# A two-layer graph-attention kernel on one core: reordering unit 0's splits and sums, v's low parts, and unit 16's loads

## The chip, the cores and the metric

One core of one Trainium2 chip runs the kernel. The metric is device time in microseconds (us), median of several runs. Engines: PE (TensorE, matmuls), DVE (VectorE), ACT (ScalarE), POOL (GpSimd) and SP (SyncE, which here only issues DMA). Each works through its own queue in order; they meet through semaphores.

## The reference

x is (128, 64, 768) fp32, adj (128, 64, 64) of zeros and ones. h starts as relu(layernorm(x)); two layers follow, each with its own weights, and x is added at the end:

```python
for l in range(2):
    m_left = einsum('bsh,oh->bso', h, W_left[l]); m_right = einsum('bsh,oh->bso', h, W_right[l])
    u_left = einsum('bih,bjh->bij', h, m_left) / temper      # and u_right with m_right
    u = u_left * adj_tri + u_left * diag_mask + u_right * swapaxes(adj_tri, 1, 2)
    e = exp(u) * adj
    attention = e / (sum(e, axis=2, keepdims=True) + 1e-10)
    h_lin = einsum('bsh,oh->bso', h, W_lin[l]) + b_lin[l]
    h = relu(layer_norm(matmul(attention, h_lin), ln_a[l], ln_b[l]))
return x + h
```

## The kernel before, in words

The 128 graphs go in groups of 8 (512 rows): 16 groups and two layers make 32 units, 0 to 15 for layer 0 and 16 to 31 for layer 1. All products run in fp16 as three passes over a high and a low part (high by high, high by low, low by high). A "split" is ACT's instruction for the high part (`hi`, `h_hi`, `m_high`, `v_high`) and then the subtraction for the low part on DVE (`lo`, `m_low`, `v_low`) or, for rows, on POOL (`h_lo`).

In a unit PE computes m in three jobs, each made of four blocks 11, 22, 12, 21, then v (h_lin) in two halves j of four blocks, and between them `scores(0..2)`, the softmax sums, and the `context` products of the unit before. Units 1 to 30 use a scheme of seven products for the four blocks (p1 to p7), which needs sums of weight blocks and of row pieces; unit 0 uses plain blocks (`m_block`, `v_block`), since its weights arrive while it runs. So unit 0 also splits and sums all weights of layer 0: nine chunks (two for each job of m, three for v). For a chunk, steps 0, 1 and B12 are splits of its blocks, `own_weight_sums` are four subtractions on DVE, and steps 2 and 3 (`weight_hi`, `weight_lo` with half 1) split the sums. `W_ORDER` is the order in which these splits are counted; PE and SP wait for positions in it.

What the steps of the change touch: `first_unit` of ACT and of DVE is an order written out by hand for unit 0; `unit` of ACT, DVE, POOL and SP the one for all others. `m_low(n, par, job, block)` (line 1188 in unit 0, 1194 later) must be done before `scores(job)` and before the next block that reuses its PSUM bank; `m_high(job, 11)` waits for the scores before. `v_block` in unit 0 begins with a bias matmul (line 1701) and `v_block(0, 22)` waits for `m_low(2, 12)`. In units 1 to 30, `v_u2` (line 1214) for j = 1 copies a product out of PSUM once v's low part (0, 21) is done, and PE's p5 waits for it; `V_ORDER` counts v's parts; line 1223 is `v_u4`, line 1250 `v_c21`. `context(i)` waits for `c_center(i - 1)` (line 1355). In a unit POOL also multiplies the mask (`tri_mask`, line 685) and takes the square root of the variances (`c_pow`, line 681). SP issues every DMA: rows, transposes of row pieces into `hop`, stores, and, around units 15 and 16, layer 1's weights that were split beforehand (`load_weights(0..2)` for m, two loads of 1344 KB each, `load_weights(3)` for v, two of 2016 KB). A row piece's ring slot is free again when its transpose has landed, and ACT's `h_hi` waits for that.

Of the kernel before, what the change touches and what calls it, by code (L numbers as in the profile page):

```python
# [48 lines left out]
def build(nc, x, adj_rows, adj_pairs, w_chunks, w_next, b_lin, ln_a, ln_b, out):  # L49
# [13 lines left out]
    with ExitStack() as ctx:  # L63
# [290 lines left out]
        V_ORDER = ((0, 11), (0, 22), (0, 12), (1, 11), (0, 21), (1, 22), (1, 12), (1, 21))  # L354

        LAST_V_ORDER = tuple((j, c) for j in range(2) for c in (11, 12, 21, 22))
        M_ORDER = (11, 22, 12, 21)

        def v_count(n, j, c):
            return 8 * n + (LAST_V_ORDER if n == UNITS - 1 else V_ORDER).index((j, c)) + 1  # L360

# [55 lines left out]
        def _(sp):  # L417
# [37 lines left out]
            def load_weights(job):  # L455
                parts = JOB_PARTS * (job + 1) if job < 3 else PARTS
                sp.wait_ge(s_part_out, 128 * parts)
                sp.wait_ge(s_p[4], 5 * (NGROUP - 1) + (job + 1 if job < 3 else 5))
                for s, home in enumerate((w_hi, w_lo) if job < 3 else (wv_hi, wv_lo)):
                    if job < 3:  # L460
                        sp.dma_start(home[:, job].rearrange("p w k c -> p (w k c)"),
                                     next_m[job, s].rearrange("p w f -> p (w f)")).then_inc(s_home[job], 16)
                    else:
                        sp.dma_start(home[:].rearrange("p w k c -> p (w k c)"),
                                     next_v[s].rearrange("p w f -> p (w f)")).then_inc(s_home[job], 16)
# [62 lines left out]
            def unit(n, layer, par):  # L528
# [33 lines left out]
                if has_next(n):  # L562
# [53 lines left out]
                if ends:  # L616
                    load_weights(2)
# [22 lines left out]
        def _(pool):  # L640
# [47 lines left out]
            def unit(n, layer, par):  # L688
                before, nl, r = has_before(n), next_layer(n, layer), 2 * (n + 1)
                prep = has_next(n)  # L690
                sums = prep and not is_plain(n + 1)
                place["pair"] = 0
                if not is_plain(n):
                    tri_mask(n)
# [63 lines left out]
        def _(act):  # L758
# [147 lines left out]
            def first_unit(n, par, nl, r):  # L906
# [13 lines left out]
                h_hi(r, A21)  # L920
                weight_hi(2, 1)
                m_high(n, par, 0, 21)
# [19 lines left out]
                bias_hi(n)  # L942
                relu(r + 1, 0, nl)
                relu(r + 1, 1, nl)
                weight_hi(5, 1)
                h_hi(r + 1, A11)
                m_high(n, par, 2, 22)
                h_hi(r + 1, A12)
# [4 lines left out]
                weight_hi(6, 1)  # L953
# [3 lines left out]
                h_hi(r + 1, S3)  # L957
                softmax(n)
# [4 lines left out]
                bank_v_high(n, par, 0, 21)  # L963
                weight_hi(7, 1)
                bank_v_high(n, par, 1, 22)
# [3 lines left out]
            def unit(n, layer, par):  # L969
# [19 lines left out]
                if is_unit(n, 1):  # L989
                    weight_hi(8, 1)  # L990
# [14 lines left out]
                u2(n, par, 1)  # L1005
                if sums:
# [52 lines left out]
                v_high(n, 1, 11)  # L1059
                if sums:  # L1060
                    h_hi(r + 1, S1)
                v_high(n, 0, 21)
                if sums:
# [25 lines left out]
        def _(dve):  # L1089
# [293 lines left out]
            def first_unit(n, par, r):  # L1383
# [34 lines left out]
                own_weight_sums(5)  # L1418
# [15 lines left out]
                bank_v_low(n, par, 0, 12)  # L1434
# [3 lines left out]
                bank_v_low(n, par, 0, 21)  # L1438
                weight_lo(7, 1)
                bank_v_low(n, par, 1, 22)  # L1440
# [3 lines left out]
            def unit(n, layer, par):  # L1444
# [23 lines left out]
                if is_unit(n, 1):  # L1468
                    c_stats(n - 1, 0)
                    c_center(n - 1, 0)  # L1470
                    own_weight_sums(8)
# [6 lines left out]
                if is_unit(n, 1):  # L1478
                    weight_lo(8, 1)
# [19 lines left out]
                m_low(n, par, 0, 21)  # L1499
                if before:  # L1500
# [8 lines left out]
                m_low(n, par, 1, 22)  # L1509
                if before:  # L1510
# [78 lines left out]
            lo(0, 0)  # L1589
# [477 lines left out]
```

## Time and profile before

| | |
|---|---|
| median of 3 runs | 2328.35 us (2328.33 to 2331.72) |
| profiled execution, own time | 2327.21 us |
| its span, first to last instruction | 2325.5 us |
| mean granted clock of PE | 0.997 of full speed |
| PE / DVE / ACT / POOL busy | 98% / 77% / 40% / 40% |

Times in the views are microseconds from the span's start in the one profiled execution. Unit 0 runs until about 107 us, unit 1 until about 179, unit 16 from about 1170; a unit takes some 70 us. A releaser in brackets is what ended the idle time in front of an instruction.

### The profile page before, as it was taken

The page shows a single profiled execution, that of the slowest core. Times are in us where ns is not written, and L with a number is a line of the kernel's source. Part 1 is how long each engine was busy: PE and PEld are TensorE (multiplying, and loading weights), DVE is VectorE, ACT ScalarE, POOL GpSimd, SP SyncE. Part 2 cuts the span into 40 slices and gives each one's busy share as a digit, 9 for nine tenths or more (in the row PEclk, how much of TensorE's full clock was granted, in tenths as well). Part 3 has the DMA queues.
Part 4 walks back from the last instruction along what each step waited for, and adds up shares of the span by engine and source line. Part 5 has one row for each costly group of instructions (what it writes and reads, how often), then busy time and mean ns, then how long its engine had stood idle before and what let it go on. Part 6 is the DMA issues. An engine that isn't in the chain of part 4 may idle for free.

```text
span 2325.5 us, 53682 instructions
## 1 busy us (share of the span) xinstructions
PE 2275.5 (98%) x21674; PEld 1809.0 (78%) x21674; DVE 1789.0 (77%) x3373; ACT 928.3 (40%) x1754; POOL 931.9 (40%) x983
## 2 busy tenths in 40 slices
PE   7899999999999999999999999999999999999998
PEld 6678777788777887777877778877778877778875
DVE  8877888778788888887667677787677777777777
ACT  6344343443443443443433434334333333343332
POOL 3344443444434534434434344344344343343420
PEclk9999999999999999999999999999999999999999
DMA  7334544454445445445585455544554545445531
GB/s 224 82 86 118 116 118 113 112 119 127 102 113 133 102 123 127 108 110 130 160 257 122 104 120 120 130 119 110 117 123 117 130 106 112 131 110 127 128 98 62
DMA packets 493352, 282.91 MB, mean 122 GB/s; under 512 B 413744, under 2 KB 442288, under 8 KB 492080
## 3 DMA queue, kind: packets, MB, share of 16 engines
q1 hardware_dynamic: 493104, 279.48, 48.3%
q8 instruction: 171, 2.80, 0.5%
q14 instruction: 77, 0.63, 0.1%
HBM read 117.57 MB, written 62.72 MB: 78 GB/s over the span
## 4 chain that ended last, share of the span: by engine, by line
PE 85%; DVE 8%; issue 3%; ACT 2%; DMA 1%; POOL 1%; DVEq 0%; ACTq 0%; SPq 0%
PE ps_a L1652 10%; PE ps_a L1648 10%; PE ps_a L1650 10%; PE ps_b L1652 5%; PE ps_b L1648 5%; PE ps_b L1650 5%; PE ps_a L1662 4%; PE ps_a L1666 4%; PE ps_a L1664 4%; PE ps_d L1652 2%; PE ps_d L1648 2%; PE ps_d L1650 2%; PE ps_s L1865 2%; PE ps_b L1664 2%; PE ps_b L1662 2%
## 5 line engine op out<-in xcount | busy, mean ns | idle before, releaser
L657 POOL TENSOR_TENSOR ring<-xr,ring 128x384 f16<-128x384 f32 x496 | 498.4, 1020 | 709.0 <-ACT ring L804 709.0
L1648 PE MATMUL ps_a<-hop,w_hi 128*128 128x256 f16 x2232 | 608.5, 273 | 0.0
L1652 PE MATMUL ps_a<-hop,w_lo 128*128 128x256 f16 x2232 | 608.4, 273 | 0.0
L1650 PE MATMUL ps_a<-hop,w_hi 128*128 128x256 f16 x2232 | 608.4, 273 | 0.0
L1194 DVE TENSOR_TENSOR m_lo<-stage,m_hi 128x512 f16<-128x512 f32 x279 | 216.1, 775 | 141.4 <-ACT m_hi L852 141.4
L852 ACT ACTIVATE m_hi<-stage 128x512 f16<-128x512 f32 x279 | 174.9, 627 | 374.1 <-DVE stage L1182 217.2
L1648 PE MATMUL ps_b<-hop,w_hi 128*128 128x256 f16 x1116 | 304.2, 273 | 1.1 <-DVE stage L1176 1.1
L1652 PE MATMUL ps_b<-hop,w_lo 128*128 128x256 f16 x1116 | 304.2, 273 | 0.0
L1650 PE MATMUL ps_b<-hop,w_hi 128*128 128x256 f16 x1116 | 304.2, 273 | 0.0
L804 ACT ACTIVATE ring<-xr 128x384 f16<-128x384 f32 x496 | 250.7, 512 | 84.1 <-DMA hop<-ring 68.9
L1648 PEld LDWEIGHTS ps_a<-hop,w_hi 128*128 128x128 f16 x2232 | 218.5, 98 | 36.1
L1650 PEld LDWEIGHTS ps_a<-hop,w_hi 128*128 128x128 f16 x2232 | 218.5, 98 | 36.0
L1662 PE MATMUL ps_a<-wv_hi,hop 128*128 128x384 f16 x720 | 235.0, 326 | 5.8 <-DVE stage L1214 5.0
L1652 PEld LDWEIGHTS ps_a<-hop,w_lo 128*128 128x128 f16 x2232 | 218.4, 98 | 25.4
L1664 PE MATMUL ps_a<-wv_lo,hop 128*128 128x384 f16 x720 | 234.7, 326 | 0.0
L1666 PE MATMUL ps_a<-wv_hi,hop 128*128 128x384 f16 x720 | 234.7, 326 | 0.0
L685 POOL TENSOR_TENSOR mask<-mask,tri 128x512 f32<-128x512 f32 x32 | 40.8, 1276 | 379.7 <-DMA mask<-adj_rows 379.7
L1324 DVE BATCH_NORM_STATS2 c_bn<-ps_c 128x6 f32<-128x384 f32 x252 | 128.7, 552 | 43.3 <-PE ps_c L1884 42.5
L1865 PE MATMUL ps_s<-hop,m_hi 128*128 128x64 f16 x1536 | 146.9, 194 | 11.9 <-DVE m_lo L1188 8.5
L1368 DVE SCALAR_TENSOR_TENSOR z<-z,c_scale,b_bc 128x768 f32<-128x768 f32 x126 | 142.1, 1128 | 14.4 <-DVE c_scale L1365 0.5
L1865 PEld LDWEIGHTS ps_s<-hop,m_hi 128*128 128x128 f16 x1536 | 137.3, 99 | 19.0 <-DVE m_lo L1188 9.0
L1652 PE MATMUL ps_d<-hop,w_lo 128*128 128x256 f16 x558 | 152.1, 273 | 0.0
(345 smaller groups left out, 5304.4 us busy)
## 6 DMA issues: line engine op xcount, KB each, us to landing
h_rows<-z SPq DMA_DIRECT2D x64, 384.0 KB, 3.0
xr<-h_rows SPq DMA_DIRECT2D x64, 384.0 KB, 3.8
xr<-x_rows SPq DMA_DIRECT2D x62, 384.0 KB, 3.9
res<-x_rows SPq DMA_DIRECT2D x62, 384.0 KB, 4.0
out<-z SPq DMA_DIRECT2D x62, 384.0 KB, 2.9
mask<-adj_rows SPq DMA_DIRECT2D x32, 256.0 KB, 2.7
hop<-ring SPq DMA_TRANSPOSE x496, 2.8
next_m<-res SPq DMA_DIRECT2D x54, 128.0 KB, 2.1
```

Source lines behind the costliest of these rows:

```text
L657: nc.gpsimd.tensor_tensor(to[:, 1, :], piece_at(pair_rows(r), i), to[:, 0, :], ALU.subtract).then_inc(s_lo, 1)
L804: nc.scalar.activation(piece_ring(r, i)[:, 0, :], piece_at(pair_rows(r), i), ACT.Copy).then_inc(s_hi, 1)
L852: nc.scalar.activation(m_at(m_hi, c), m_part(stage[:, slot_of(c), :]), ACT.Copy).then_inc(s_m_hi, 1)
L1194: nc.vector.tensor_tensor(m_at(m_lo, c), m_part(stage[:, slot_of(c), :]), m_at(m_hi, c), ALU.subtract).then_inc(s_m_lo, 1)
L1368: nc.vector.scalar_tensor_tensor(rows_of(n, i), rows_of(n, i), c_scale[:, i:i + 1], b_bc[:], ALU.mult, ALU.add).then_inc(s_z2, 1)
L1648: nc.tensor.matmul(to, w_hi[:, i, w, k, at], h[:, k, :], start=(fresh and oo == 0 and k == 0), stop=False, skip_group_check=True)
L1650: nc.tensor.matmul(to, w_hi[:, i, w, k, at], h[:, HK + k, :], start=False, stop=False, skip_group_check=True)
L1652: ins = nc.tensor.matmul(to, w_lo[:, i, w, k, at], h[:, k, :], start=False, stop=(k == HK - 1), skip_group_check=True)
L1662: nc.tensor.matmul(to, h[:, k, at], wv_hi[:, w, k, :], start=(fresh and k == 0), stop=False, skip_group_check=True)
L1664: nc.tensor.matmul(to, h[:, k, at], wv_lo[:, w, k, :], start=False, stop=False, skip_group_check=True)
L1666: ins = nc.tensor.matmul(to, h[:, HK + k, at], wv_hi[:, w, k, :], start=False, stop=(k == HK - 1), skip_group_check=True)
L1865: nc.tensor.matmul(to, hi, h[:, o % HK, at], start=(o == 0 and blk == 0 and q == 0), stop=False, skip_group_check=True)
```

## The change

Unit 0: the low parts of m for job 0, block 21, job 1, blocks 11, 12 and 21, go ahead of weight sums and block splits on ACT and DVE; step 0 of chunks 4 to 8 goes ahead of the other steps; sums of chunks 4 and 5 come after the next rows' statistics, those of chunks 6 and 7 after a low part of v. The sums and splits of chunk 8 move back in unit 1, the sums behind `m_low(0, 21)`, which comes after the second context's centring, and the splits behind `m_low(1, 22)`. For units 1 to 30 `V_ORDER` puts (0, 21) ahead of (1, 11), so that `v_u2` for j = 1 comes before the low part (1, 11). At unit 16 the loads of job 2 go from the end of unit 15 to behind the next rows' load, the low half of v's weights goes behind four transposes, and `tri_mask` behind four row pieces. At the start two row pieces are split around chunk 1's weight. No arithmetic changes.

```diff
-        W_ORDER = (blocks_of((0, 1)) + blocks_of((2, 3)) + sums_of((0, 1)) + sums_of((2, 3)) + blocks_of((4, 5))
-                   + blocks_of((6, 7, 8)) + sums_of((4, 5)) + sums_of((6,)) + sums_of((7,)) + sums_of((8,)))
+        W_ORDER = (blocks_of((0, 1)) + blocks_of((2, 3)) + sums_of((0, 1)) + blocks_of((4, 5))[:2] + sums_of((2, 3))
+                   + blocks_of((4, 5))[2:] + blocks_of((6, 7, 8)) + sums_of((4, 5, 6, 7, 8)))
...
-        V_ORDER = ((0, 11), (0, 22), (0, 12), (1, 11), (0, 21), (1, 22), (1, 12), (1, 21))
+        V_ORDER = ((0, 11), (0, 22), (0, 12), (0, 21), (1, 11), (1, 22), (1, 12), (1, 21))
+        FIRST_V_ORDER = ((0, 11), (0, 22), (0, 12), (1, 11), (0, 21), (1, 22), (1, 12), (1, 21))
...
# SyncE, load_weights(3) issues wv_hi alone; in unit:
+            def load_low_weights():
+                sp.dma_start(wv_lo[:].rearrange("p w k c -> p (w k c)"),
+                             next_v[1].rearrange("p w f -> p (w f)")).then_inc(s_home[3], 16)
...
                     load_rows(n, nl, 0)
+                if begins:
+                    load_weights(2)
...
                         transpose(n, r, i)
+                if begins:
+                    load_low_weights()
...
-                if ends:
-                    load_weights(2)
# GpSimd, unit
-                if not is_plain(n):
+                if not is_plain(n) and not begins:
                     tri_mask(n)
...
                     h_lo(r, A22)
+                if begins:
+                    tri_mask(n)
# ScalarE, first_unit
-                weight_hi(2, 1)
                 m_high(n, par, 0, 21)
+                hi(4, 0)
+                hi(5, 0)
+                h_hi(r, A22)
+                weight_hi(2, 1)
+                m_high(n, par, 1, 11)
                 weight_hi(3, 1)
-                h_hi(r, A22)
-                m_high(n, par, 1, 11)
-                for step in (0, 1, B12):
+                for step in (1, B12):
                     hi(4, step)
                     hi(5, step)
+                m_high(n, par, 1, 22)
                 h_hi(r, S2)
-                m_high(n, par, 1, 22)
+                for c in (6, 7, 8):
+                    hi(c, 0)
+                m_high(n, par, 1, 12)
                 h_hi(r, S3)
-                for step in (0, 1, B12):
+                m_high(n, par, 1, 21)
+                for step in (1, B12):
                     for c in (6, 7, 8):
                         hi(c, step)
-                m_high(n, par, 1, 12)
                 h_hi(r, S1)
-                m_high(n, par, 1, 21)
+                bias_hi(n)
                 h_hi(r, S4)
-                weight_hi(4, 1)
...
# ScalarE, unit: unit 1's weight_hi(8, 1) from behind u4(0) to behind u2(1)
# VectorE, first_unit
                 weight_lo(1, 1)
+                m_low(n, par, 0, 21)
                 own_weight_sums(2)
                 own_weight_sums(3)
-                m_low(n, par, 0, 21)
+                lo(4, 0)
+                lo(5, 0)
+                m_low(n, par, 1, 11)
                 weight_lo(2, 1)
                 weight_lo(3, 1)
-                m_low(n, par, 1, 11)
-                for step in (0, 1, B12):
+                for step in (1, B12):
                     lo(4, step)
                     lo(5, step)
                 m_low(n, par, 1, 22)
-                for step in (0, 1, B12):
+                m_low(n, par, 1, 12)
+                for c in (6, 7, 8):
+                    lo(c, 0)
+                m_low(n, par, 1, 21)
+                for step in (1, B12):
                     for c in (6, 7, 8):
                         lo(c, step)
-                m_low(n, par, 1, 12)
-                own_weight_sums(4)
-                m_low(n, par, 1, 21)
+                bias_lo(n)
                 place["pair"] = 1
                 x_stats(r + 1, 0)
                 x_stats(r + 1, 1)
-                own_weight_sums(5)
                 m_low(n, par, 2, 11)
                 x_shift(r + 1, 0)
                 x_shift(r + 1, 1)
-                bias_lo(n)
+                own_weight_sums(4)
+                own_weight_sums(5)
+                m_low(n, par, 2, 22)
                 weight_lo(4, 1)
-                m_low(n, par, 2, 22)
                 weight_lo(5, 1)
                 m_low(n, par, 2, 12)
                 m_low(n, par, 2, 21)
+                bank_v_low(n, par, 0, 11)
                 own_weight_sums(6)
-                bank_v_low(n, par, 0, 11)
-                weight_lo(6, 1)
                 bank_v_low(n, par, 0, 22)
                 masked(n)
                 shifted(n)
+                weight_lo(6, 1)
                 bank_v_low(n, par, 0, 12)
...
# VectorE, unit
                 m_low(n, par, 0, 21)
+                if is_unit(n, 1):
+                    own_weight_sums(8)
...
                 m_low(n, par, 1, 22)
+                if is_unit(n, 1):
+                    weight_lo(8, 1)
...
                 v_c21(n, par, 0)
-                v_low(n, 1, 11)
                 v_low(n, 0, 21)
                 v_u2(n, par, 1)
+                v_low(n, 1, 11)
```

## Rows read from the trace of the kernel before

**Rows 1.** The page, busy time of each engine.
```profile
PE 2275.5 (98%) x21674; PEld 1809.0 (78%) x21674; DVE 1789.0 (77%) x3373; ACT 928.3 (40%) x1754; POOL 931.9 (40%) x983
```

**Rows 2.** Waits of PE: line, releaser, us in total, times, longest.
```profile
PE ps_s L1865 <- DVE m_lo L1188: 8.5, 2, 7.1
PE ps_a L1662 <- DVE stage L1214: 5.0, 9, 0.9
PE ps_c L1882 <- DVE z L1355: 3.8, 2, 2.7
PE ps_s L1865 <- DVE m_lo L1194: 3.3, 2, 2.9
...
PE ps_b L1648 <- DVE stage L1176: 1.1, 1, 1.1
PE ps_a L1701 <- DVE v_lo L1267: 1.1, 1, 1.1
```

**Rows 3.** Busy by stage in unit 0: PE, PEld, DVE, ACT, POOL, clock, DMA.
```profile
38.27:67.18 28.91, 21.16 (x228) 18.64 (x225) 28.60 (x37) 15.65 (x29) 14.46 (x10) 0.95 0.37 80
67.18:81.56 14.38, 13.64 (x138) 11.57 (x139) 12.60 (x25) 8.87 (x14) 4.74 (x5) 0.86 0.12 23
```

**Rows 4.** Timeline of DVE in unit 0: start, duration, instruction, idle before.
```profile
38.27 0.55 DVE L1127 TENSOR_TENSOR hop<-hop 128x384 f32<-128x384 f32 x1
...
67.18 0.68 DVE L1188 SCALAR_TENSOR_TENSOR m_lo<-ps_d,m_hi 128x512 f16<-128x512 f32 x1
...
77.87 0.69 DVE L1188 SCALAR_TENSOR_TENSOR m_lo<-ps_b,m_hi 128x512 f16<-128x512 f32 x1 [1.46 <-ACT m_hi L838]
...
81.56 0.68 DVE L1188 SCALAR_TENSOR_TENSOR m_lo<-ps_a,m_hi 128x512 f16<-128x512 f32 x1
...
82.86 1.24 DVE L1127 TENSOR_TENSOR z<-z 128x384 f32<-128x384 f32 x1
```

**Rows 5.** Timeline of PE in unit 0, first matmul of v's block (0,22).
```profile
82.30 0.34 PE L1701 MATMUL ps_a<-res,bias_ones 128*128 128x384 f16 x1 [0.37 <-DVE m_lo L1188]
```

**Rows 6.** Three stretches: columns as in rows 3, then GB/s.
```profile
68.00:75.00 7.00, 7.00 (x87) 6.42 (x88) 6.68 (x19) 3.67 (x6) 1.34 (x2) 0.77 0.01 2
1190.00:1195.00 5.00, 3.96 (x34) 3.02 (x32) 4.84 (x10) 0.00 (x0) 2.23 (x3) 1.00 0.98 410
1201.60:1204.60 3.00, 2.89 (x51) 2.84 (x52) 1.20 (x5) 0.68 (x2) 2.92 (x4) 0.53 0.69 198
```

**Rows 7.** Timeline of DVE in unit 1.
```profile
118.40 0.55 DVE L1127 TENSOR_TENSOR hop<-hop 128x384 f32<-128x384 f32 x1
...
123.37 1.82 DVE L1092 SCALAR_TENSOR_TENSOR wv_lo<-hop,wv_hi 128x768 f16<-128x768 f32 x2
...
149.71 0.69 DVE L1194 TENSOR_TENSOR m_lo<-stage,m_hi 128x512 f16<-128x512 f32 x1 [0.70 <-ACT m_hi L852]
```

**Rows 8.** Timeline of PE, first matmul of unit 1's second scores.
```profile
152.03 0.19 PE L1865 MATMUL ps_s<-hop,m_hi 128*128 128x64 f16 x1
```

**Rows 9.** Timeline of DVE in unit 3, v's sum.
```profile
316.18 2.49 DVE L1257 TENSOR_TENSOR v_lo<-stage,v_hi 128x384 f16<-128x384 f32 x2
318.71 0.56 DVE L1214 SCALAR_TENSOR_TENSOR stage<-ps_a,blin_bc 128x384 f32<-128x384 f32 x1
```

**Rows 10.** Timeline of ACT in the same place.
```profile
316.30 0.52 ACT L869 ACTIVATE v_hi<-stage 128x384 f16<-128x384 f32 x1 [0.22 <-DVE stage L1250]
```

**Rows 11.** Waits of DVE over the whole span, one row.
```profile
DVE stage L1223 <- PE ps_a L1666: 66.1, 59, 1.9
```

**Rows 12.** Timeline of ACT in unit 16.
```profile
1199.60 0.52 ACT L804 ACTIVATE ring<-xr 128x384 f16<-128x384 f32 x1 [9.80 <-DMA hop<-ring]
```

**Rows 13.** DMA issues around unit 16: count, KB each, us to landing.
```profile
wv_lo<-next_v SPq DMA_DIRECT2D x1, 2016.0 KB, 18.1
```

**Rows 14.** Timeline of POOL in unit 16.
```profile
1186.56 1.27 POOL L685 TENSOR_TENSOR mask<-mask,tri 128x512 f32<-128x512 f32 x1 [15.46 <-DMA mask<-adj_rows]
```

**Rows 15.** Timeline of DVE in unit 16, centring of the third context.
```profile
1205.63 1.02 DVE L1355 SCALAR_TENSOR_TENSOR z<-ps_c,c_mv,a_bc 128x768 f32<-128x768 f32 x1 [2.79 <-DMA h_rows<-z]
```

More of the change, by code:

```diff
@@ L359, in v_count @@
         def v_count(n, j, c):
-            return 8 * n + (LAST_V_ORDER if n == UNITS - 1 else V_ORDER).index((j, c)) + 1
+            order = FIRST_V_ORDER if n == 0 else LAST_V_ORDER if n == UNITS - 1 else V_ORDER
+            return 8 * n + order.index((j, c)) + 1
         def m_count(job, c):
@@ L458, in load_weights @@
                 sp.wait_ge(s_p[4], 5 * (NGROUP - 1) + (job + 1 if job < 3 else 5))
[L459 to L465, printed above, removed]
+                for s, home in enumerate((w_hi, w_lo) if job < 3 else ()):
+                    sp.dma_start(home[:, job].rearrange("p w k c -> p (w k c)"),
+                                 next_m[job, s].rearrange("p w f -> p (w f)")).then_inc(s_home[job], 16)
+                if job == 3:
+                    sp.dma_start(wv_hi[:].rearrange("p w k c -> p (w k c)"),
+                                 next_v[0].rearrange("p w f -> p (w f)")).then_inc(s_home[job], 16)
+            def load_low_weights():
+                sp.dma_start(wv_lo[:].rearrange("p w k c -> p (w k c)"),
+                             next_v[1].rearrange("p w f -> p (w f)")).then_inc(s_home[3], 16)
             def load_rows(n, layer, j):
@@ L691, in unit @@
                 sums = prep and not is_plain(n + 1)
+                begins = is_unit(n, NGROUP)
                 place["pair"] = 0
-                if not is_plain(n):
+                if not is_plain(n) and not begins:
                     tri_mask(n)
@@ L920, in first_unit @@
                 h_hi(r, A21)
+                m_high(n, par, 0, 21)
+                hi(4, 0)
+                hi(5, 0)
+                h_hi(r, A22)
                 weight_hi(2, 1)
-                m_high(n, par, 0, 21)
+                m_high(n, par, 1, 11)
                 weight_hi(3, 1)
-                h_hi(r, A22)
-                m_high(n, par, 1, 11)
-                for step in (0, 1, B12):
+                for step in (1, B12):
                     hi(4, step)
                     hi(5, step)
+                m_high(n, par, 1, 22)
                 h_hi(r, S2)
-                m_high(n, par, 1, 22)
+                for c in (6, 7, 8):
+                    hi(c, 0)
+                m_high(n, par, 1, 12)
                 h_hi(r, S3)
-                for step in (0, 1, B12):
+                m_high(n, par, 1, 21)
+                for step in (1, B12):
                     for c in (6, 7, 8):
                         hi(c, step)
-                m_high(n, par, 1, 12)
                 h_hi(r, S1)
-                m_high(n, par, 1, 21)
+                bias_hi(n)
                 h_hi(r, S4)
-                weight_hi(4, 1)
                 place["pair"] = 1
                 m_high(n, par, 2, 11)
-                bias_hi(n)
                 relu(r + 1, 0, nl)
                 relu(r + 1, 1, nl)
+                h_hi(r + 1, A11)
+                weight_hi(4, 1)
+                h_hi(r + 1, A12)
+                m_high(n, par, 2, 22)
                 weight_hi(5, 1)
-                h_hi(r + 1, A11)
-                m_high(n, par, 2, 22)
-                h_hi(r + 1, A12)
                 h_hi(r + 1, A21)
@@ L952, in first_unit @@
                 m_high(n, par, 2, 21)
-                weight_hi(6, 1)
                 bank_v_high(n, par, 0, 11)
@@ L957, in first_unit @@
                 h_hi(r + 1, S3)
+                weight_hi(6, 1)
                 softmax(n)
@@ L963, in first_unit @@
                 bank_v_high(n, par, 0, 21)
+                bank_v_high(n, par, 1, 22)
                 weight_hi(7, 1)
-                bank_v_high(n, par, 1, 22)
                 bank_v_high(n, par, 1, 12)
@@ L988, in unit @@
                 u4(n, par, 0)
-                if is_unit(n, 1):
-                    weight_hi(8, 1)
                 if prep:
@@ L1005, in unit @@
                 u2(n, par, 1)
+                if is_unit(n, 1):
+                    weight_hi(8, 1)
                 if sums:
@@ L1058, in unit @@
                 v_high(n, 0, 12)
-                v_high(n, 1, 11)
                 if sums:
@@ L1062, in unit @@
                 v_high(n, 0, 21)
+                v_high(n, 1, 11)
                 if sums:
@@ L1438, in first_unit @@
                 bank_v_low(n, par, 0, 21)
+                bank_v_low(n, par, 1, 22)
                 weight_lo(7, 1)
-                bank_v_low(n, par, 1, 22)
                 bank_v_low(n, par, 1, 12)
@@ L1470, in unit @@
                     c_center(n - 1, 0)
-                    own_weight_sums(8)
                 if stats:
@@ L1477, in unit @@
                     c_center(n - 1, 0)
-                if is_unit(n, 1):
-                    weight_lo(8, 1)
                 if stats:
@@ L1509, in unit @@
                 m_low(n, par, 1, 22)
+                if is_unit(n, 1):
+                    weight_lo(8, 1)
                 if before:
@@ L1589, in _ @@
             lo(0, 0)
+            first_lo(0, A12)
             place["pair"] = 1
@@ L1592, in _ @@
             lo(1, 0)
-            for i in (A12, A21):
-                for r in range(2):
-                    first_lo(r, i)
+            first_lo(1, A12)
+            for r in range(2):
+                first_lo(r, A21)
             lo(0, 1)
```

## Prediction

> **What bounds the kernel now.** I read the page's busy line first, then the waits of TensorE (PE), then the stages around each wait, then the queues behind them. PE is busy for 98% of the span [rows 1], so a new order can win little more than what PE idles, and what a low clock costs after an idle stretch. PE's waits [rows 2] sit in four places. In unit 0 the scores wait 8.5 us in two pieces, 7.1 and 1.4, for low parts of m (line 1188), and a bias matmul of v waits 1.1. In unit 1 a context waits 2.7 and a pass 1.1. In unit 16 scores wait 2.9 and a context 3.8 - 2.7 = 1.1. In units 1 to 30 products of v's sum wait 5.0 in all, nine times, at most 0.9. Together 8.5 + 1.1 + 2.7 + 1.1 + 2.9 + 1.1 + 5.0 = 22.4 us: 1% is the ceiling.
>
> Behind unit 0's wait stands VectorE (DVE): from 38.27 to 67.18 it is busy 28.60 of 28.91 us, from there to 81.56 12.60 of 14.38, and GpSimd (POOL) works 14.46 us beside the first stretch [rows 3]. A subtraction of 384 fp32 elements, both operands in SBUF, takes DVE 0.55 us at 38.27, and 1.24 at 82.86, where POOL adds rows [rows 4]. So DVE's queue, stretched by POOL, is what unit 0 runs by; PE's wait is only its visible end.
>
> **Unit 0.** Before, m_low(0,21) stands behind eight weight sums, and m_low(1,21), at 67.18 [rows 4], behind the splits of chunks 6 to 8 and the sums of chunk 4. The change puts each ahead of that work. The first wait, 1.4, goes. For the second, four sums and six half splits move behind it, ten instructions of 0.55 or more, so the scores of job 1 start 5 us or more sooner, and most of the 7.1 goes there.
>
> What is late next: v's block (0,22) waits for m_low(2,12), at 81.56 now [rows 4], and PE is 0.37 too early for it already [rows 5]. Ahead of m_low(2,12) the new order holds exactly the DVE instructions of the old (sums 2 to 5 and their splits, all splits of blocks, statistics, bias); they are only permuted. It can come sooner by DVE's idle time alone: 1.46 us for ScalarE's (ACT) m_hi, queued behind weight work [rows 4]; the new order has ACT there earlier. Against that I charge 0.3, an estimate, for the next rows' statistics, now asked for about when their load lands. Collisions with POOL I take as evened out, between two bounds: of the 14.46 us that POOL works beside the first stretch some may now fall beside DVE work that doesn't collide, a gain up to 3 by estimate; and POOL's last subtraction and four additions for the next rows, beside the 1.24 us rows after 81.56 now, can come to lie before m_low(2,12): 5 x (1.24 - 0.55) = 3.4 lost. So m_low(2,12) comes 1.5 - 0.3 = 1.2 sooner, and PE, up to 8.5 early by then, stands some 7 us in front of v's block (0,22) instead of in front of the scores.
>
> A 7.1 wait has a second price. After it the granted clock was 0.77 over the 7.00 us from 68.00 [rows 6], so part of them ran at the 1.2 GHz level: 7.00 x 0.23 = 1.6 us lost. Before, that loss was covered, as PE had to wait again at 82.30; the same stall now stands where nothing later covers it, and the 1.6 are paid. The 1.1 wait for v_lo(0,22) goes: chunk 6's split is moved behind it. The first pieces (half A12 split ahead of chunk 1's weight) save at most what SyncE's (SP's) issue order lets through, 0.1 by estimate. ACT's moves (bias, block splits) follow DVE's and are covered by DVE's full queue. Unit 0: 1.2 - 1.6 + 1.1 + 0.1 = 0.8 gained, between 0.8 - 3.4 = -2.6 and all its waits and the clock, 8.5 + 1.1 + 1.6 = 11.2.
>
> The Trainium skill, SBUF - State Buffer, section Who interferes with whom, says that a DVE instruction with two SBUF inputs and a GpSimd one that reads SBUF exclude each other for whole instructions. The trace agrees in kind (0.55 against 1.24). By that rule all row work laid beside such DVE work lengthens DVE's chain: it speaks against this reordering, and is rival 4 below.
>
> **Unit 1.** The sums of chunk 8 (four from 118.40 on, 2.2 us) and its two splits (1.82) leave the place before c22(0) [rows 7], 4.0 us in all, so both waits, 1.1 and 2.7, should go. But sums and splits now lie behind m_low(0,21) and m_low(1,22), still ahead of m_low(1,21), which ends at 149.71 + 0.69 = 150.40 [rows 7], and PE needs it at 152.03 [rows 8]. DVE waits little there, so I let that end stand: PE can come 152.03 - 150.40 = 1.6 sooner and then waits. In ACT's queue chunk 8's splits now wait for the sums, with m_high(1,11) and the copy u4 behind them, for which PE waits next; without POOL beside the sums there is room. Unit 1: 1.6 gained, between 0 (sums at 1.24 each hold ACT) and 3.8.
>
> **v's sum, units 1 to 30.** In a unit with a 0.9 wait DVE spends 2.49 us from 316.18 on the low parts (1,11) and (0,21), partly beside POOL, and v_u2 follows at 318.71 [rows 9]; ACT has the high part (0,21) at 316.30 + 0.52 = 316.82 [rows 10]. Now DVE idles some 0.6 for that high part, does one low part (0.55 to 1.24), then v_u2: at 317.4 to 318.1, 0.6 to 1.3 sooner. The idle 0.6 is covered by DVE's slack right behind it: line 1223 waits 66.1 us for PE in 59 times, 1.1 each [rows 11]. (1,11)'s low part, 1 us later, is next needed by the copy t1 after a whole pass. Of 5.0 I take 4.4, between 0 and 5.0.
>
> **Unit 16.** ACT stands 9.80 us for the landing of a transpose [rows 12], issued behind wv_lo's 2016 KB, which took 18.1 us to land [rows 13]. POOL stands 15.46 in front of tri_mask for the mask [rows 14], with a variance's root and the row pieces queued behind. The change puts wv_lo behind the four transposes, job 2's two 1344 KB loads behind the next rows' load, and tri_mask behind the row pieces. At 410 GB/s [rows 6] 2016 KB take 5.0 us: the transposes land that much sooner, and the 2.9 and the 1.1 go, with the clock after the first, 0.53 over 3.00 us [rows 6], 1.4: 5.4 in all. Late next: the context stores come to lie behind wv_lo. DVE waits for one at 1205.63 already [rows 15]; PE gets 5 us earlier, the store only some 3, by estimate, so PE waits about 2 at the third context. Unit 16: 3.4, between 2 and 5.4. The Trainium skill, DMA: Bandwidth & Descriptors, section Queues, rings and completion order, has each DMA engine take a queue's descriptors in ring order; the long landings agree.
>
> **Sum.** 0.8 + 1.6 + 4.4 + 3.4 = 10.2 us. The profiled execution took 2327.2, 1.7 more than its span, and 1.1 less than the median 2328.35. From it 2317.0 follows, from the median 2318.2, which I predict.
>
> **The rivals.** (1) The forecast, 2318.2, own range 2314 to 2322: 0.42. (2) Unit 0's chain itself gets shorter, as fewer of its instructions meet POOL: 3 us, the stall too short to lower the clock (1.6), unit 16 in full (2.0): 10.2 + 6.6 = 16.8, 2311.6; with every wait gone, 22.4 + 1.6 + 1.4 = 25.4, 2303. For it: POOL works half of the first stretch. Against it: POOL has the same work to do. 0.22. (3) v's sum is not sooner, since its low part waits for ACT: 10.2 - 4.4 = 5.8, 2322.6. For it: ACT ends the high part only at 316.82, and the old order fills that time. 0.14. (4) The five POOL instructions come to lie before m_low(2,12), and unit 1's sums meet POOL: 10.2 - 3.4 - 1.6 = 5.2, 2323.2. 0.12. (5) The change doesn't do what it says: later units hand the gains back, 2327 to 2329. 0.05. (6) Slower: the 0.6 us that DVE now idles in each of 30 units is not covered at line 1223: up to 18, less the 5.8 of the rest, 2340.6; it decides once more than 5.8 / 30 = 0.2 us a unit reach PE. Against it the mean slack of 1.1. 0.05.
>
> **How the numbers follow.** 0.2%, 4.7 us, is what a measurement of this kernel tells from no change: bounds 2323.7 and 2333.0. Faster: 0.42 + 0.22 + 0.10 of (3) + 0.07 of (4) = 0.81; same 0.04 + 0.05 + 0.05 = 0.14; slower 0.05. The range 2309 to 2325 leaves out the lower part of (2), (5) and (6), about 0.18.
>
> **What would show it.** Right: unit 0's scores of job 1 wait under 2 us, and 5 to 8 us with a low clock behind it stand before line 1701, v's block (0,22); unit 1's 2.7 and 1.1 are gone and 1 to 2 stand before its second scores; no waits for line 1214; unit 16's scores don't wait, its third context does, for z. Wrong: no stall before (0,22), waits for line 1214 that stay, or new ones in units 2 to 15.

## The result and the profile after

The changed kernel takes 2324.83 us (median of 16 runs, 2321.63 to 2326.76); the kernel before, run beside it, took 2328.4 (16 runs). The ratio is 0.998, 95% interval 0.9973 to 0.9987: faster by 3.6 us between the medians, where the prediction said 10.2. The interval leaves 1 out, though 3.6 is less than the 4.7 us that the prediction took for what a measurement tells from no change. The profiled execution has a span of 2325.0 us against 2325.5, and is the slowest of the 16.

PE's busy line has hardly moved [rows 1]:

```profile
PE 2276.0 (98%) x21674; PEld 1810.8 (78%) x21674; DVE 1781.0 (77%) x3373; ACT 926.6 (40%) x1754; POOL 917.3 (39%) x983
```

PE's waits after (line, releaser, us in total, times, longest; the kernel's start is left out):

```profile
PE ps_c L1903 <- DVE z L1370: 8.2, 3, 6.8
PE ps_a L1722 <- DVE m_lo L1203: 6.7, 1, 6.7
PE ps_s L1886 <- DVE m_lo L1209: 5.1, 3, 3.2
PE ps_s L1886 <- DVE m_lo L1203: 2.1, 1, 2.1
PE ps_b L1710 <- DVE b_bc L1107: 1.4, 1, 1.4
PE ps_a L1903 <- DVE v_lo L1282: 1.2, 1, 1.2
```

Against [rows 2] the nine waits of v's sum are gone altogether. Unit 0's 7.1 before the scores has become 6.7 before v's block (0,22) (line 1722, which was 1701), with 2.1 left before the scores and a new 1.4 for a split of the weights (line 1710): 10.2 in all, where line 1865's 8.5 and line 1701's 0.4 [rows 5] and 1.1 made 10.0 before. New are 6.8 before a context (line 1903) in unit 16 and 3.2 before scores (line 1886) in unit 1; of the 2.9 before unit 16's scores 1.7 is left.

A ledger says it better than the list of waits. In each unit I take the start of the matmul that sums the softmax, in the kernel before less in the changed one, from the two traces; the differences from unit to unit are what each stage won (+) or lost (-), in us:

| stage | predicted | changed kernel | its part alone |
|---|---|---|---|
| unit 0 | +0.8 | -0.3 | -0.2 |
| unit 1 | +1.6 | -2.6 | -2.3 |
| units 2 to 15 and 17 to 31 (v's sum) | +4.4 | +7.3 and +1.9 | +7.3 and +2.3 |
| unit 16 | +3.4 | -5.9 | -3.4 |

The last column is from the traces of experiments 1 to 4. So two terms clearly had the wrong sign, unit 0's came to about nothing, and one was too small by half.

The changed kernel's column adds up to 0.4, not to the 3.6 between the medians: the execution profiled before was 1.1 us faster than its median, the one after 1.9 slower. And an entry of one execution can differ where nothing was changed. Unit 1, whose part of the change is in none of experiments 1 to 3 and 5 to 7, comes out at 0.0 in the traces of 1, 2, 3 and 5, and at -1.6 in those of 6 and 7; unit 16, whose part is not in experiment 4, at -3.3 there. In unit 1 it is the clock: behind the same wait of 2.7 us it was 1.00 in the kernel before and 0.66 in experiment 6, in this order (columns: busy PE, PEld, DVE, ACT, POOL, then the granted clock, DMA share, GB/s):

```profile
130.80:135.80 5.00, 4.94 (x42) 4.02 (x42) 4.85 (x9) 1.15 (x2) 3.81 (x4) 1.00 0.75 146
130.80:135.80 5.00, 5.00 (x28) 3.48 (x29) 4.85 (x8) 1.15 (x3) 3.81 (x4) 0.66 0.74 144
```

**Unit 0.** DVE, then PE (timeline: start, duration, instruction, idle before):

```profile
62.08 0.68 DVE L1203 SCALAR_TENSOR_TENSOR m_lo<-ps_d,m_hi 128x512 f16<-128x512 f32 x1
...
72.97 1.15 DVE L1144 TENSOR_TENSOR v_lo<-v_lo 128x384 f32<-128x384 f32 x1
...
78.16 3.24 DVE L1107 SCALAR_TENSOR_TENSOR w_lo<-v_lo,w_hi 128x768 f16<-128x768 f32 x2
81.33 0.68 DVE L1203 SCALAR_TENSOR_TENSOR m_lo<-ps_a,m_hi 128x512 f16<-128x512 f32 x1
```

```profile
82.06 0.50 PE L1722 MATMUL ps_a<-res,bias_ones 128*128 128x384 f16 x1 [6.73 <-DVE m_lo L1203]
```

The low part for the scores of job 1 starts at 62.08, 5 us sooner than at 67.18 [rows 4], but m_low(2,12), at 81.33, only 0.2 sooner than at 81.56. DVE's idle time ahead of it did shrink by 1.2 us, as I had given: the 1.46 of [rows 4] is gone and 0.30 is new. But of the 24 weight sums ahead of it, which took 0.54 to 0.56 us each in the kernel before, five now lie beside GpSimd's row work, two of them at 72.97 and 74.75, and all 24 take 16.5 us instead of 13.3. The 39 weight splits ahead of it take 37.4 instead of 39.8. The pair at 78.16 is slow beside GpSimd's rows (3.24; an undisturbed pair took 1.82 [rows 7]), but it was as slow before (3.16). The balance, 0.7 lost, is most of the 1.0 that is missing.

**Unit 1.** DVE, then POOL:

```profile
132.24 1.35 DVE L1142 TENSOR_TENSOR hop<-hop 128x384 f32<-128x384 f32 x1
133.62 1.24 DVE L1144 TENSOR_TENSOR hop<-hop 128x384 f32<-128x384 f32 x1
134.89 1.24 DVE L1147 TENSOR_TENSOR hop<-hop 128x384 f32<-128x384 f32 x1
136.16 0.56 DVE L1149 TENSOR_TENSOR hop<-hop 128x384 f32<-128x384 f32 x1
...
143.06 3.26 DVE L1107 SCALAR_TENSOR_TENSOR wv_lo<-hop,wv_hi 128x768 f16<-128x768 f32 x2
...
152.52 0.69 DVE L1209 TENSOR_TENSOR m_lo<-stage,m_hi 128x512 f16<-128x512 f32 x1 [0.70 <-ACT m_hi L863]
```

```profile
131.72 1.45 POOL L674 TENSOR_TENSOR xr<-xr 128x384 f32<-128x384 f32 x1
133.13 1.31 POOL L678 TENSOR_TENSOR xr<-xr 128x384 f32<-128x384 f32 x1
134.52 1.19 POOL L682 TENSOR_TENSOR xr<-xr 128x384 f32<-128x384 f32 x1
...
142.91 2.59 POOL L665 TENSOR_TENSOR ring<-xr,ring 128x384 f16<-128x384 f32 x2 [3.17 <-ACT ring L815]
```

Three sums take 1.24 to 1.35 us beside POOL's additions, and the fourth 0.56 when POOL has ended. The splits take 3.26 beside POOL's subtractions, against 1.82 [rows 7]. The work moved here is 7.7 us long; where it came from it was 4.0. So m_low(1,21) starts at 152.52 instead of 149.71 [rows 7], and the second scores at 153.27 instead of 152.03 [rows 8].

**v's sum**, in unit 3, DVE:

```profile
319.25 0.56 DVE L1272 TENSOR_TENSOR v_lo<-stage,v_hi 128x384 f16<-128x384 f32 x1 [0.59 <-ACT v_hi L880]
319.85 0.56 DVE L1229 SCALAR_TENSOR_TENSOR stage<-ps_a,blin_bc 128x384 f32<-128x384 f32 x1
```

As predicted: DVE idles 0.59 for ACT's high part, does one low part in 0.56, then the sum. The two in 2.49 us of [rows 9] have become one. That one falls between two of POOL's subtractions:

```profile
318.10 0.91 POOL L665 TENSOR_TENSOR ring<-xr,ring 128x384 f16<-128x384 f32 x1 [1.21 <-ACT ring L815]
320.12 0.92 POOL L665 TENSOR_TENSOR ring<-xr,ring 128x384 f16<-128x384 f32 x1 [1.12 <-ACT ring L815]
```

**Unit 16.** SP's queue (start, time to issue), ACT, DVE and PE, and the issues in the stretch (KB each, median us to landing):

```profile
1183.92 11.75 SPq L495 DMA_TRANSPOSE hop<-ring  x4
1195.72 0.57 SPq L470 DMA_DIRECT2D wv_lo<-next_v  x1
1196.35 1.98 SPq L531 DMA_DIRECT2D h_rows<-z  x2
...
1192.86 0.52 ACT L815 ACTIVATE ring<-xr 128x384 f16<-128x384 f32 x1 [7.35 <-DMA hop<-ring]
...
1206.21 1.02 DVE L1370 SCALAR_TENSOR_TENSOR z<-ps_c,c_mv,a_bc 128x768 f32<-128x768 f32 x1 [10.11 <-DMA h_rows<-z]
...
1207.29 0.50 PE L1903 MATMUL ps_c<-v_hi,att_hi 128*128 128x384 f16 x1 [6.81 <-DVE z L1370]
```

```profile
wv_lo<-next_v SPq DMA_DIRECT2D x1, 2016.0 KB, 9.5
h_rows<-z SPq DMA_DIRECT2D x2, 384.0 KB, 10.1
```

The first two stores are issued right behind wv_lo's load and take 10.1 us to land; before, these two took 3.9. DVE, which writes z again only when the first store has landed, waits 10.11 us instead of 2.79 [rows 15], and PE waits 6.81 at the third context. The Trainium skill, DMA: Bandwidth & Descriptors, section Queues, rings and completion order, has descriptors of a queue consumed in ring order on each DMA engine; the trace agrees: 10.1 us against 3.9 for the same store.

In this trace each of the three long waits has a low clock behind it (columns as above):

```profile
82.00:86.00 4.00, 3.94 (x13) 1.89 (x14) 3.93 (x6) 0.52 (x1) 3.92 (x5) 0.53 0.76 227
153.20:158.20 5.00, 4.93 (x66) 4.21 (x67) 3.51 (x14) 1.23 (x2) 1.48 (x2) 0.66 0.51 170
1207.20:1212.20 5.00, 4.92 (x21) 3.03 (x22) 4.12 (x10) 1.94 (x4) 1.24 (x2) 0.50 0.01 1
```

So PE ran for all or a part of these stretches at the 1.2 GHz level. By estimate, 4.00 x 0.47 = 1.9 us in unit 0, 5.00 x 0.34 = 1.7 in unit 1, and 5.00 x 0.50 = 2.5 in unit 16 come on top of the waits. In unit 1 PE's waits grew from 3.9 to 4.6 us, and behind the old one the clock was 1.00: 0.7 + 1.7 = 2.4 of the 2.6 lost. In unit 16 they grew from 4.0 to 8.5, and the clock had cost 1.4 before [rows 6]: 4.5 + 2.5 - 1.4 = 5.6 of the 5.9.

### The profile page after: what moved, and what is told of

The parts are those of the page before. It is cut to its first block, busy times and chain, and to the rows that moved or that the text cites. A ratio compares the mean times of both kernels' runs of the same rounds, so it can differ in the third digit from the quotient of the medians.

```text
span 2325.0 us, 53682 instructions
## 1 busy us (share of the span) xinstructions
PE 2276.0 (98%) x21674; PEld 1810.8 (78%) x21674; DVE 1781.0 (77%) x3373; ACT 926.6 (40%) x1754; POOL 917.3 (39%) x983
## 4 chain that ended last, share of the span: by engine, by line
PE 92%; DVE 5%; DMA 2%; issue 1%; ACT 1%; POOL 1%; SPq 0%; DVEq 0%; ACTq 0%
PE ps_a L1669 10%; PE ps_a L1671 10%; PE ps_a L1673 10%; PE ps_b L1673 5%; PE ps_b L1669 5%; PE ps_a L1683 5%; PE ps_b L1671 5%; PE ps_a L1687 5%; PE ps_a L1685 5%; PE ps_d L1673 2%; PE ps_d L1671 2%; PE ps_d L1669 2%; PE ps_b L1683 2%; PE ps_b L1687 2%; PE ps_b L1685 2%; PE ps_s L1886 2%
## 5 line engine op out<-in xcount | busy, mean ns | idle before, releaser
L665 POOL TENSOR_TENSOR ring<-xr,ring 128x384 f16<-128x384 f32 x496 | 484.1, 989 | 736.9 <-ACT ring L815 736.8
L1370 DVE SCALAR_TENSOR_TENSOR z<-ps_c,c_mv,a_bc 128x768 f32<-128x768 f32 x125 | 127.3, 1018 | 40.6 <-DMA h_rows<-z 27.8
L1669 PE MATMUL ps_d<-hop,w_hi 128*128 128x256 f16 x558 | 152.1, 273 | 0.0
```

Source lines behind the costliest of these rows:

```text
L665: nc.gpsimd.tensor_tensor(to[:, 1, :], piece_at(pair_rows(r), i), to[:, 0, :], ALU.subtract).then_inc(s_lo, 1)
L1669: nc.tensor.matmul(to, w_hi[:, i, w, k, at], h[:, k, :], start=(fresh and oo == 0 and k == 0), stop=False, skip_group_check=True)
```

## Experiments

All times are medians; each ratio is to the kernel before in the same series. Traces are one execution each.

**1 to 4: each part alone on the kernel before.** The edits are the hunks of the change, taken apart:

```
p_v:    V_ORDER = (..., (0, 12), (0, 21), (1, 11), (1, 22), ...)   # and the v_high / v_low calls
p_u16:  load_weights(2), load_low_weights() and tri_mask(n) at their new places
p_u0:   W_ORDER, the calls of unit 0 and the first pieces
p_u1:   own_weight_sums(8), weight_hi(8, 1), weight_lo(8, 1) at their new places
```

v's order: 

> The kernel before with v's new order alone. The theory read from the trace of the changed kernel: v's sum is worth about 9 us (7.3 over units 2 to 15, 1.9 over units 17 to 31), 2319 us. The prediction's term: 4.4, never above the 5.0 of the waits, 2324. If the gain in those units was only unit 1's lateness being caught up: near 0.

Measured: 2318.41 us against 2330.61, ratio 0.995 (0.9937 to 0.9964). By the medians v's sum is worth 12.2 us, more than the whole prediction.

Unit 16: 

> The kernel before with unit 16's loads and mask alone. The theory read from the trace of the changed kernel: the stores behind the low half of v's weights land late, the third context waits some 7 us with a low clock behind it, and 4 to 6 us are lost, 2333. The prediction's term: 3.4 gained, 2325.

Measured: 2335.45, ratio 1.0019 (1.0009 to 1.0029): a loss. Its trace has the same wait, 6.5 us at the third context.

Unit 0: 

> The kernel before with unit 0's order alone, unit 1 left as it was. The theory, which the prediction shares: the stall moves from the scores to v's block (0,22), whose low part of m comes no sooner; within 1 us of before. The rival, by which unit 0's stall is a matter of its queue's order alone: most of the 8.5 us gained, 2320.

Measured: 2331.18, ratio 1.0005 (0.9997 to 1.0014): nothing that can be told from no change. The stall stands before v's block (0,22) with 6.7 us.

Unit 1: 

> The kernel before with chunk 8's sums and splits moved later in unit 1 alone. The theory read from the trace of the changed kernel: the sums meet GpSimd's additions, the low part of m for the second scores comes late, and 1 to 3 us are lost, 2330. The prediction's term: 1.6 gained, 2327. If the loss in unit 1 came only from unit 0's new order (its work handed down): near the 1.6 gained as well.

Measured: 2333.51, ratio 1.0009 (1.0000 to 1.0018). The sums again take 1.35, 1.24 and 1.24 us, and the second scores wait 3.19, with unit 0's order as it was: the wait is not handed down by unit 0. The interval of the time touches no change.

The four differences from 1 add up to -0.17%, 4.0 us gained; the whole change measured -0.2%. Each has an interval of some 0.1% to either side; within that the parts don't hide each other.

**5: is it the order of v's low parts, or GpSimd beside them?** Here v's order stays, and one of ACT's row pieces moves, so that POOL's subtraction starts later:

```
                 v_high(n, 1, 11)
-                if sums:
-                    h_hi(r + 1, S1)
                 v_high(n, 0, 21)
+                if sums:
+                    h_hi(r + 1, S1)
```

> The kernel before, v's order as it was, with ScalarE's row piece S1 put behind the high part (0,21), so that GpSimd's subtraction of that row comes about 1 us later, behind VectorE's two low parts. The theory, by which v's sum was late because these two low parts (2.49 or 1.74 us) meet GpSimd's subtractions: the pair takes some 1.1 us in every unit, the waits for line 1214 go, and 8 to 12 us are won, 2317 to 2322. The rival, by which only the order of the low parts counts (one low part less ahead of the sum): under 2 us won.

Measured: 2319.82 against 2327.56, ratio 0.9969 (0.9958 to 0.998). DVE in unit 3, at the place of [rows 9]:

```profile
316.34 1.23 DVE L1257 TENSOR_TENSOR v_lo<-stage,v_hi 128x384 f16<-128x384 f32 x2
...
317.61 0.56 DVE L1214 SCALAR_TENSOR_TENSOR stage<-ps_a,blin_bc 128x384 f32<-128x384 f32 x1
```

The same two low parts take 1.23 us instead of 2.49, and in units 2 to 15 the ledger wins what v's new order alone wins, unit by unit (+0.2 to +0.4, or +1.1 in the four units with [rows 2]'s longest waits). The low parts were late because POOL's subtractions lay beside them. The new order leaves only one of them ahead of the sum, and that one clear of POOL: in the rows of unit 3 above it takes 0.56.

Why more than the 5.0 us of waits? The weight loads' own waits (PEld) in the kernel before:

```profile
PEld ps_a L1662 <- DVE stage L1214: 13.0, 19, 1.3
```

In ten more units than PE's list shows, PE's own idle time is too short to be listed, but the next weights were held up all the same (0.4 to 0.6 us each in most). In units 2 to 15 the ledger wins 0.2 to 0.4 in ten units and 1.1 in four, 7.3 in all. And the count of late units differs from trace to trace where v's code is the same. With v's order and ACT's row pieces as before, seven other profiles, one each of kernels changed elsewhere, have between 4 and 22 of these waits in PE's list, 2.5 to 9.9 us; the kernel of experiment 2 has

```profile
PE ps_a L1671 <- DVE stage L1223: 9.9, 22, 0.9
```

where [rows 2] has nine times, 5.0. These seven take from 2.6 us less to 0.5 more than the kernel before over units 2 to 15, and 0.4 to 7.9 more over units 17 to 31. All eight profiles with the new order or this experiment's edit win the same 7.3 over units 2 to 15. One profile sampled a quantity that varies, and I took its sample as the ceiling.

**6, 7: which half of unit 16's edit loses?** Low half of v's weights alone, then the rest alone:

```
u16_lo:    only load_low_weights() behind the four transposes
u16_rest:  only load_weights(2) behind load_rows(n, nl, 0), and tri_mask(n) behind the row pieces
```

> The kernel before with the load of v's low half alone put behind the four transposes; job 2's loads and the mask stay as they were. The theory, by which the stores behind that load make unit 16's loss: 3 to 5 us slower, 2333. The rival, by which job 2's loads or the late mask make it: within 1 us of before, or the prediction's gain.

Measured: 2330.45 against 2327.56, ratio 1.0016 (1.0006 to 1.0025). The third context waits 4.8 us.

> The kernel before with job 2's two loads moved ahead of the transposes' weights and the mask behind the row pieces; both halves of v's weights are loaded together as before. The theory: no loss here, within 2 us of before either way. The rival, by which this part makes unit 16's loss: 3 to 5 us slower.

Measured: 2328.34, ratio 1.0009 (1.0000 to 1.0018). I had expected no loss; its trace has one. ACT's wait for a transpose [rows 12] has grown, and PE's scores wait 5.97 us instead of 2.9:

```profile
1201.78 0.52 ACT L807 ACTIVATE ring<-xr 128x384 f16<-128x384 f32 x1 [11.64 <-DMA hop<-ring]
```

Job 2's loads were issued at 1173.65 and 1174.96 before, and at 1176.12 and 1176.53 here; v's loads follow at almost the same time as before. The train of loads ahead of the transposes starts later and ends later. With the lead or lag taken off that the ledger has up to unit 15, the transpose of [rows 12] lands 2.5 us later than before here, and 4.5 us sooner in experiment 6. The mask's move is in this run too and was not measured by itself. Which share of this is an execution's chance stays open: with unit 16's loads as before, the ledger's unit 16 lasts 75.7 to 79.2 us over seven profiles; with the changed loads 79.4 to 81.8 over four; here 79.1.

**8: the load behind the first two stores,** on the changed kernel:

```
                     for i in (A11, A12, A21, A22):
                         transpose(n, r, i)
-                if begins:
-                    load_low_weights()
                 ...
                     transpose(n, r, S2)
                     transpose(n, r, S3)
+                if begins:
+                    load_low_weights()
```

> The changed kernel, with the load of v's low half moved behind the first two context stores. The theory, by which unit 16 loses because the first stores' way through the queue lies behind that load: the third context's 6.8 us wait goes, the third store or what follows lands in time, and 6 to 8 us are won on the changed kernel, 2317 to 2319. The rival, that unit 16 loses by the two loads of job 2 that were moved ahead of the rows' transposes, or by the mask: the wait stays near 5 us, under 2 us won.

Measured: 2317.74 against 2326.87, ratio 0.996 (0.9946 to 0.9973). PE's waits from 1180 to 1230 us:

```profile
PE ps_a L1683 <- DMA wv_lo<-next_v: 1.1, 1, 1.1
PE ps_c L1903 <- DVE z L1370: 1.1, 1, 1.1
PE ps_a L1683 <- DVE stage L1220: 0.2, 1, 0.2
PE ps_s L1886 <- DVE m_lo L1209: 0.2, 1, 0.2
```

The stores land in 5.1 us, the 6.8 us wait is gone, and unit 16's entry in the ledger is +2.2 instead of -5.9. Now PE waits 1.1 for the load itself (2.6 in experiment 14): there is not much room behind this place.

**9, 10: unit 1's sums where GpSimd is idle,** on the kernel before. The first puts the splits behind m_low(1,21), the second ahead of it:

```
+                if is_unit(n, 1):
+                    own_weight_sums(8)
                 m_low(n, par, 1, 11)
                 ...
                 m_low(n, par, 1, 12)
+                if is_unit(n, 1):          # second run; the first has
+                    weight_lo(8, 1)        # these two behind m_low(1,21)
```

> The kernel before with chunk 8's sums and splits moved later in unit 1 again, but to where GpSimd has no row work in the trace: the sums ahead of m_low(1,11), the splits behind m_low(1,21). The theory, by which the changed place loses because the sums and splits meet GpSimd's row work: the sums take some 0.56 us each, m_low(1,21) ends no later than before, and 1.5 to 4 us are won on before. The rival, by which any such work ahead of the second scores is too late: 2 us slower, as with the move alone.

Measured: 2330.57 against 2327.56, ratio 1.0015 (1.0006 to 1.0024). The sums take 0.55 to 0.56 us each, m_low(1,21) starts at 148.57, and the second scores at 149.32, 2.7 sooner than [rows 8]. Then c22(2) came late, and PE lost 5.1 us. SP's waits in unit 1 say why:

```profile
SPq L487 <- DVE wv_lo L1092: 5.1, 1, 5.1
```

The last transposes reuse the pieces of hop that chunk 8's splits read; SP waited for the splits, and with it the next rows' load behind the transposes.

> As the run before it, the sums of chunk 8 ahead of m_low(1,11), but the splits behind m_low(1,12) and ahead of m_low(1,21), where the trace of that run shows GpSimd idle, so that the transposes get the pieces of hop as early as before. The theory, by which unit 1's loss is GpSimd's row work beside chunk 8's: m_low(1,21) ends at about 150.4 us, the second scores start 0.9 to 1.6 us sooner than before, the wait of 5.1 goes, and the time is 0 to 2 us below before. The rival, by which the stage is lost for any place ahead of the second scores: 2 to 3 us above before, as with the changed place.

Measured: 2328.39 against 2328.75, ratio 0.9996 (0.9987 to 1.0005). DVE and PE, then the stretch behind PE's wait:

```profile
145.78 1.89 DVE L1092 SCALAR_TENSOR_TENSOR wv_lo<-hop,wv_hi 128x768 f16<-128x768 f32 x2
...
150.96 0.69 DVE L1194 TENSOR_TENSOR m_lo<-stage,m_hi 128x512 f16<-128x512 f32 x1 [0.70 <-ACT m_hi L852]
...
151.71 0.24 PE L1866 MATMUL ps_s<-hop,m_hi 128*128 128x64 f16 x1 [2.60 <-DVE m_lo L1194]
```

```profile
151.70:154.70 3.00, 2.99 (x51) 2.92 (x52) 0.27 (x1) 0.79 (x2) 0.00 (x0) 0.53 0.88 211
```

Sums and splits are undisturbed, and the second scores start at 151.71; this execution ran 0.8 late from unit 0 on, so they come 0.32 + 0.8 = 1.1 sooner. The wait of 2.60 then costs 3.00 x 0.47 = 1.4 at the low clock, and the ledger's unit 1 is -0.2. Like is to be held against like here, each with a low clock behind its wait: unit 1 lasts 75.7 us with the change's place (experiment 4), 73.7 here, and 75.0 with the old place in the traces of experiments 6 and 7. So GpSimd beside the moved work costs 2.0. Without it the move wins 1.3 where the old place's 2.7 us wait has the low clock behind it too, and nothing where it hasn't (73.5 in the kernel before). The medians can't tell this run from before.

**11, 12: the other two on the changed kernel.** Chunk 8's sums in unit 0's last blocks of v, and its splits ahead of unit 1's first context statistics; and in unit 0 m_low(2,22) and m_low(2,12) ahead of the sums of chunks 4 and 5:

```
f1:  bank_v_low(n, par, 1, 12)
    +own_weight_sums(8)
     bank_v_low(n, par, 1, 21)
f0:  x_shift(r + 1, 1)
    +m_low(n, par, 2, 22)
    +m_low(n, par, 2, 12)
     own_weight_sums(4)
```

> The changed kernel, with the sums of chunk 8 put back ahead, in unit 0's last blocks of v, where VectorE has idle stretches (1.4, 2.2, 1.0, 2.5 us), and chunk 8's splits behind unit 1's low parts of m. The theory, by which unit 1 loses as the sums lie ahead of m_low(1,21) beside GpSimd's additions: the waits of 1.2 and 3.2 us and the low clock behind them go, 4 to 6 us won on the changed kernel, 2319 to 2321. The rival, that they only move into unit 0's tail: under 1 us won.

Measured: 2319.99 against 2326.87, ratio 0.9972 (0.9961 to 0.9984). Unit 1 in the ledger: +3.7 instead of -2.6, for 0.4 more lost in unit 0.

> The changed kernel, with m_low(2,22) and m_low(2,12) put ahead of the sums of chunks 4 and 5 and their splits in unit 0. The theory, by which the stall ahead of v's block (0,22) is what is queued ahead of m_low(2,12): some 9 instructions go behind it, the 6.7 us wait and the low clock's 1.5 go, and 5 to 8 us are won on the changed kernel, 2317 to 2320. The rival, that unit 0's stall is VectorE's total work and moves on to v's own low parts or splits: under 2 us won.

Measured: 2317.72, ratio 0.9961 (0.9949 to 0.9974). Unit 0: +7.3 instead of -0.3, for 1.1 more lost in unit 1. The stall was what stood ahead of m_low(2,12) in DVE's queue, work that nothing needs so early.

**13, 14: all together.** All three moves; then also m_low(1,21) ahead of the first splits of chunks 6 to 8:

```
+                m_low(n, par, 1, 21)
                 for c in (6, 7, 8):
                     lo(c, 0)
-                m_low(n, par, 1, 21)
```

> The changed kernel with all three moves together. If they add up, 16 to 22 us are won on the changed kernel, 2303 to 2309; if unit 0's stall only moves on, some 2312.

Measured: 2308.74 against 2326.87, ratio 0.9923 (0.9911 to 0.9935): 18.1 us faster than before. By the ratios this is 0.57% below the changed kernel, some 13 us, less than the 16 expected, though the time itself lies among those expected; the three moves by themselves make 0.20, 0.08 and 0.19%, so they add up. The mean granted clock of the profiled execution is 0.999, where the changed kernel had 0.995. PE's largest waits behind the start:

```profile
PE ps_c L1900 <- DVE z L1369: 2.6, 2, 1.3
PE ps_s L1883 <- DVE m_lo L1202: 2.5, 1, 2.5
```

> The kernel with all three moves, and in unit 0 also m_low(1,21) ahead of the first splits of chunks 6 to 8. If the 2.5 us wait of unit 0's scores is that queue order: it goes, and 2 to 3 us are won on the kernel with the three moves, 0.991 of before. If it moves on to v's blocks: no difference, 0.992.

Measured: 2307.17 against 2328.75, ratio 0.9909 (0.9895 to 0.9922), which can't be told from the run before. The 2.5 us wait is gone, but v's next block, line 1719, now waits 2.9 for its own low part, where it waited 0.4: here the stall did only move on.

## Why the prediction was wrong, step by step

- **Unit 0, +0.8 (measured -0.3): the mechanism was right.** The stall moved to v's block (0,22) with a low clock behind it, 6.7 us and 1.9 where I had said some 7 and 1.6. "1.2 sooner" was 0.2. The term that failed is "Collisions with POOL I take as evened out": sums ahead of m_low(2,12) got 3.1 us longer beside POOL's rows, splits 2.4 shorter, 0.7 lost on balance.
- **Unit 1, +1.6 (measured -2.6): wrong.** The failed step is "DVE waits little there, so I let that end stand", with "without POOL beside the sums there is room". POOL's additions run just there, and they stand in the trace of before too (four from 133.57 on, up to 1.71 us each). Sums and splits took 7.7 us instead of 4.0, and m_low(1,21) came 2.8 later instead of at the same time. Nor did I charge the clock behind the new wait, which I had charged in unit 0; it is 1.7 here, the larger part of the loss, and 1.4 in experiment 10.
- **v's sum, +4.4 (measured 9.2 in the trace; between the medians 12.2 alone, and 7.7 in experiment 5, whose ledger over these units is the same to 0.4): the mechanism was right, the term too small.** The failed bound is "between 0 and 5.0": waits of PE in one execution were taken as the whole, though the weight loads' own waits stood at 13.0 in the same trace.
- **Unit 16, +3.4 (measured -5.9): wrong, and the largest miss.** The failed step is "PE gets 5 us earlier, the store only some 3, by estimate, so PE waits about 2": the store was issued sooner, but ended DVE's wait at 1206.21 instead of 1205.63 though the whole place came 4.4 us early (the ledger up to unit 15), so it landed some 5 us late for its place, as it lay behind 2016 KB; PE waited 6.8. I had named the ring order, used it for the transposes, and not priced it for the stores that come to lie behind the same load; at the 410 GB/s of [rows 6], from which I took the transposes' 5.0 us, the same 5.0 were due here. Nor did the transposes come 5 sooner: by the same ACT row that ends the wait [rows 12], and with the 4.4 taken off, they came 2.3 sooner, with job 2's loads starting some 2 later. The 5.0 was near for wv_lo's load alone (4.5 in experiment 6); job 2's loads, which the sum put at nothing, took about half of it back.

The sign came out right only because v's sum paid for two losses, and that is luck. Rival 4, with 0.12, had unit 1's sums meeting POOL, which happened, and its 2323.2 lies near the 2324.83 measured; but that is luck too, as it kept 4.4 for v's sum and 3.4 for unit 16.

## What to carry to other kernels

Read the place that work goes to with the same care as the place it leaves: which engine shares a resource with it there (here GpSimd's rows, twice the duration), and for a DMA what comes to lie behind it in its queue, each thing priced at the bytes ahead of it. Where a wait shows up in some repeats of a loop and not in others, its sum in one profile is a sample and not a ceiling; look at the weight loads' waits too, which show lateness that a busy matmul covers. And a new wait of several us on TensorE is charged with the low clock behind it, wherever it is put.

## What the runs showed of the hardware

- A pair of splits on DVE (128x768) took 1.82 us alone and 3.16 to 3.27 beside POOL's subtractions, of which a pair took 2.59 instead of 1.88 in unit 1; POOL's additions took 1.2 to 1.45 there beside DVE's sums, and 1.00 in the kernel before without them. The Trainium skill, SBUF — State Buffer, section Who interferes with whom, says that a DVE instruction with two inputs in SBUF contends with a GpSimd one that reads SBUF, and that the shared pair of ports is held for whole instructions; the traces agree in kind, and both sides pay.
- At the third context of unit 16, PE ran 5.00 us at a clock of 0.50, the 1.2 GHz level throughout, behind a wait of 6.81; behind the 1.1 us waits in experiment 8's unit 16 the clock stayed at 1.00. Over all 16 traces, behind the start and ahead of the end, the clock fell in or behind each of PE's 25 waits of 3.2 us and more, in 7 of the 23 between 2.0 and 3.0, and in none between 1.0 and 2.0. Behind unit 1's old wait of 2.7 us it stayed at 1.00 in five traces and stood at 0.66 and 0.69 over 5 us in two, with the same code there.
- The first two 384 KB stores of unit 16 took 3.9 us (median) to land in the kernel before, 5.1 in experiment 8, and 10.1 right behind a 2016 KB load.
